# Reordered vector, gather and transpose queues in a fused language-model tower

## The edit

VectorE, GpSimd and the sync queue do the same operations in another order. On VectorE, the scaling of a norm tile (layer_norm) comes after the statistics of the next tile, finish(b, 0) comes ahead of xn_lo(n, 3) and of add_taps(m, 3), and finish(b, 1) ahead of silu(m, 3). On GpSimd each layer_rstd comes ahead of an h_lo and a gather_z, and the four residual gathers come after the taps of tile (m + 1, 1). On the sync queue, the turning of h tiles 2 and 3 comes behind the stores of output tiles 0 and 1. layer_norm of tiles 2 and 3 waits for xn_lo instead of xn_hi of the tile two before.

```diff
--- before.py
+++ after.py
@@ -258,13 +258,13 @@
                 turn_h(1, t)
             for n in range(1, NB):
                 for t in range(TT):
-                    if n + 1 < NB and t < TT - 1:
+                    if n + 1 < NB and t < 2:
                         turn_h(n + 1, t)
                     turn_xn(n, t)
                 for t in range(TT):
                     store(n - 1, t)
-                    if n + 1 < NB and t == 0:
-                        turn_h(n + 1, TT - 1)
+                    if n + 1 < NB and t < 2:
+                        turn_h(n + 1, t + 2)
             for t in range(TT):
                 store(NB - 1, t)
             for s in range(2):
@@ -383,27 +383,24 @@
                 more = m + 1 < NB
                 if conv:
                     gather_gate(m, 1)
+                layer_rstd(n, 0)
+                if conv:
                     h_lo(m, 0)
                     gather_z(m, 2)
-                layer_rstd(n, 0)
+                layer_rstd(n, 1)
                 if conv:
                     gather_gate(m, 2)
                     h_lo(m, 1)
                     gather_z(m, 3)
-                layer_rstd(n, 1)
+                layer_rstd(n, 2)
                 if conv:
                     gather_taps(m, 3)
-                layer_rstd(n, 2)
+                layer_rstd(n, 3)
                 if conv:
                     gather_gate(m, 3)
                     h_lo(m, 2)
                 if more:
                     gather_z(m + 1, 0)
-                layer_rstd(n, 3)
-                if conv:
-                    for t in range(TT):
-                        gather_residual(m, t)
-                if more:
                     gather_taps(m + 1, 0)
                     gather_gate(m + 1, 0)
                 if conv:
@@ -411,8 +408,11 @@
                 if more:
                     gather_z(m + 1, 1)
                     gather_taps(m + 1, 1)
+                if conv:
+                    for t in range(TT):
+                        gather_residual(m, t)
+                if more:
                     gather_taps(m + 1, 2)
-
 
         @block.scalar
         def _(act):
@@ -617,7 +617,8 @@
             def layer_norm(n, slot, t):
                 dve.wait_ge(rstd_done, TT * n + t + 1)
                 if t >= 2:
-                    dve.wait_ge(xn_hi_done, TT * n + t - 1)
+
+                    dve.wait_ge(xn_lo_done, TT * n + t - 1)
                 nc.vector.tensor_scalar(xn[:, t % 2:t % 2 + 1, :], h1[:, bass.ds(slot + t, 1), :], mv[:, t, 0:1], rstd[:, t:t + 1],
                                         ALU.subtract, ALU.mult).then_inc(xn_done, 1)
 
@@ -684,32 +685,31 @@
                 layer_stats(n, slot_n, 0)
                 if conv:
                     silu(m, 1)
+                layer_stats(n, slot_n, 1)
                 layer_norm(n, slot_n, 0)
                 if conv:
                     gate(m, 1)
-                layer_stats(n, slot_n, 1)
+                layer_stats(n, slot_n, 2)
+                layer_norm(n, slot_n, 1)
                 xn_lo(n, 0)
                 if conv:
                     add_taps(m, 2)
-                layer_norm(n, slot_n, 1)
-                layer_stats(n, slot_n, 2)
+                layer_stats(n, slot_n, 3)
+                layer_norm(n, slot_n, 2)
                 xn_lo(n, 1)
                 if conv:
                     silu(m, 2)
-                layer_norm(n, slot_n, 2)
-                if conv:
                     gate(m, 2)
-                layer_stats(n, slot_n, 3)
+                layer_norm(n, slot_n, 3)
                 xn_lo(n, 2)
-                layer_norm(n, slot_n, 3)
+                finish(b, slot_b, 0)
                 xn_lo(n, 3)
                 if conv:
                     add_taps(m, 3)
-                finish(b, slot_b, 0)
+                finish(b, slot_b, 1)
                 if conv:
                     silu(m, 3)
                     gate(m, 3)
-                finish(b, slot_b, 1)
                 if more:
                     add_taps(m + 1, 0)
                 finish(b, slot_b, 2)
```

## The program it belongs to

```python
hard_emb = emb_table[input_ids]
h = rms_norm(einsum('bsd,ed->bse', rms_norm(hard_emb, norm_weight), proj_weight))
# mixing layer: x = layernorm(h), inner width 1024
x_proj = einsum('btc,dc->btd', x, w_in)
xi, gate = split(x_proj, 2)
xc = depthwise_causal_conv(xi, conv_w, 4 taps) + conv_b
h = h + einsum('btd,cd->btc', silu(xc) * D * silu(gate), w_out)
# feed-forward layer: x = layernorm(h), inner width 2048
u = einsum('bsd,fd->bsf', x, W1)
q = clip(round(u / 0.1), -32768, 32767)
h = h + einsum('bsf,df->bsd', gelu(q * 0.1), W2)
```

## Baseline

| | before |
|---|---|
| median of 3 runs | 1509.21 us (1491.91 to 1516.5) |
| the profiled execution | 1517.66 us, its span 1515.8 us |
| granted TensorE clock, mean | 0.928 |
| TensorE matmul busy | 1295.7 us (85%) |
| VectorE busy | 862.6 us (57%) |
| ScalarE busy | 593.1 us (39%) |
| GpSimd busy | 668.4 us (44%) |
| DMA | 274.38 MB, mean 181 GB/s |

### One profiled run, no edit

How to read it: one execution, slowest core, us unless ns; L and a number is a source line. 1 busy time by engine, 2 the same in 40 slices (tenths; PEclk the granted TensorE clock), 3 DMA queues, 4 the chain that set the end, 5 groups by cost and what they waited for, 6 DMA issues and landing times.

```text
span 1515.8 us, 15583 instructions
## 1 busy us (share of the span) xinstructions
PE 1295.7 (85%) x5682; PEld 571.4 (38%) x5682; DVE 862.6 (57%) x862; ACT 593.1 (39%) x615; POOL 668.4 (44%) x592
## 2 busy tenths in 40 slices
PE   6132688799989898989979898989979898989999
PEld 2011233344434343434434343434434343434444
DVE  2675575475656657484656657484646657372411
ACT  1351441524425162624425162624325162624332
POOL 1673556164453717264454627273454627160100
PEclk8566879999999999999999999999999999999999
DMA  8999879677593939588584949486584929582100
GB/s 319 376 302 140 197 223 230 137 181 216 138 253 100 249 115 253 154 199 217 135 239 112 232 139 244 145 202 213 139 235 112 287 83 250 139 185 64 35 21 28
DMA packets 269131, 274.38 MB, mean 181 GB/s; under 512 B 212403, under 2 KB 212531, under 8 KB 267062
## 3 DMA queue, kind: packets, MB, share of 16 engines
q0 software_dynamic: 51200, 184.57, 39.8%
q1 hardware_dynamic: 217910, 89.57, 29.3%
HBM read 204.08 MB, written 19.67 MB: 148 GB/s over the span
## 4 chain that ended last, share of the span: by engine, by line
PE 49%; POOL 20%; DVE 10%; issue 7%; DMA 6%; ACT 4%; DVEq 3%; SPq 1%; ACTq 0%
PE pf L786 28%; PE py L800 18%; POOL th L335 6%; DVE zbuf L593 4%; POOL zbuf L295 4%; POOL tapbuf L295 3%; POOL rstd L341 3%; POOL gbuf L295 3%; DMA xn_t<-act 3%; DVEq L612 2%; PE pm L771 2%; DVE zbuf L604 2%; DVE zbuf L598 2%; DMA tapbuf<-tap_rows,ids 1%; ACT act L481 1%
## 5 line engine op out<-in xcount | busy, mean ns | idle before, releaser
L800 PE MATMUL py<-w2t,a_t 128*128 128x512 f16 x2048 | 480.0, 398 | 90.4 <-DVE out_sb L637 90.4
L786 PE MATMUL pf<-xn_t,w1t 128*128 128x512 f16 x2048 | 452.9, 384 | 39.5 <-DMA xn_t<-act 28.6
L771 PE MATMUL pm<-wot,h_t 128*128 128x512 f16 x1536 | 344.7, 387 | 73.1 <-DMA h_t<-th 66.0
L295 POOL DMA_INDIRECT tapbuf<-tap_rows,ids x192 | 235.7, 1228 | 276.2 <-DVE zbuf L593 227.8
L800 PEld LDWEIGHTS py<-w2t,a_t 128*128 128x128 f16 x2048 | 207.2, 102 | 360.6 <-DVE out_sb L637 97.3
L786 PEld LDWEIGHTS pf<-xn_t,w1t 128*128 128x128 f16 x2048 | 201.9, 99 | 287.8 <-issue 39.6
L631 DVE TENSOR_TENSOR a_t<-act,a_t 128x1024 f16<-128x1024 f32 x128 | 156.7, 1224 | 265.9 <-ACT act L481 265.9
L593 DVE TENSOR_TENSOR zbuf<-zbuf,tapbuf 128x1024 f32<-128x1024 f32 x192 | 250.9, 1307 | 79.1 <-DMA tapbuf<-tap_rows,ids 73.0
L771 PEld LDWEIGHTS pm<-wot,h_t 128*128 128x128 f16 x1536 | 151.3, 99 | 264.4 <-issue 47.5
L295 POOL DMA_INDIRECT gbuf<-gate_rows,ids x64 | 69.7, 1089 | 323.0 <-DVE zbuf L604 313.9
L472 ACT ACTIVATE a_t<-pf 128x1024 int16<-128x1024 f32 x128 | 131.0, 1023 | 184.3 <-PE pf L786 184.3
(11 more groups left out here) (62 smaller groups left out, 383.2 us busy)
## 6 DMA issues: line engine op xcount, KB each, us to landing
out_dram<-out_sb SPq DMA_DIRECT2D x64, 256.0 KB, 6.2
a_t<-in_L_ffn_W_dram SPq DMA_DIRECT2D x8, 1024.0 KB, 10.6
w2t<-in_L_attn_w_in_dram SPq DMA_DIRECT2D x4, 1024.0 KB, 15.0
tapbuf<-tap_rows,ids POOLq DMA_INDIRECT x192, 6.9
h<-in_L_attn_conv_w_dram SPq DMA_DIRECT2D x1, 2048.0 KB, 15.7
a_t<-in_L_attn_w_out_dram SPq DMA_DIRECT2D x2, 1024.0 KB, 23.4
h_t<-th SPq DMA_TRANSPOSE x128, 5.3
xn_t<-act SPq DMA_TRANSPOSE x128, 6.2
```

Source lines behind the costliest of these rows:

```text
L295: nc.gpsimd.indirect_dma_start(out=dst, out_offset=None, in_=table, in_offset=bass.IndirectOffsetOnAxis(ap=ids[:, lag, g:g + 1], axis=0)). ...
L771: mm = nc.tensor.matmul(pm[t % 2][:, :], h_t[:, s, k, t * P:(t + 1) * P], wot[:, w, k, :], start=(k == 0 and s == w), stop=(k == KI - 1 an ...
L786: mm = nc.tensor.matmul(pf[p % 2][:, j, :], w1t[:, w, k, cols], xn_t[:, s, k, :], start=(k == 0 and w == s), stop=(k == KD - 1 and (w, s) ...
L800: mm = nc.tensor.matmul(py[t % 2][:, :], a_t[:, s, k, tile], w2t[:, w, k, :], start=(k == 0 and s == w), stop=(k == KF - 1 and (s, w) == p ...
```

## Timing with the edit

The edit saved 8.0% of the run time.

| | before | after |
|---|---|---|
| median | 1503.61 us (1491.91 to 1516.5, 4 runs) | 1380.58 us (1377.1 to 1400.27, 4 runs) |
| ratio to before, 95% interval | | 0.920 (0.911 to 0.929) |
| span of the profiled execution | 1515.8 us | 1378.1 us |
| mean granted TensorE clock | 0.928 | 0.959 |

The new order is faster by 8.0%, 123 us between the medians. The ratio is over the fast runs alone and leaves out the 1400.27 us of after, so it differs a little from that of the medians. The page of after: busy times, the granted clock in 40 slices, and the three groups of TensorE's block work (busy us, mean ns | idle before, releaser).

What follows compares the result with a forecast made beforehand. TensorE was taken to bound the loop over blocks; 1509 us less 90.4 us of 14 bank waits and 27 us of slow restarts gave 1392 us, range 1374 to 1428.

Steps and rivals of the forecast that it cites:

- The sum: Whole kernel: from 1509 us, less 90.4 us of 14 bank waits and 27 us of slow restarts, leaves 1392 us.
- The restart term: Second pair of down tiles after each stop: 15.87 us against 13.98, 1.9 us more, 14 x 1.9 = 27 us.
- one place only: TensorE stands still only between second and third down tile, awaiting a py bank freed by finish(b, 0); 90.4 us in 14.
- The times of the norm chain: VectorE, block shown: last scaling moves from 762.14 to near 755 us, finish near 757, so the third tile needs no wait.
- the reason given: GpSimd: the last scaling runs at 762.14 us because each reciprocal root stands behind a lower-half subtraction and a gather.
- what each part brings: VectorE, stop of 7.63 us: moving finish alone starts it some 4 us earlier; the rest must come from the norm chain.
- slack: Stores, the turning of h tiles 2 and 3 and residual gathers move into time with several microseconds to spare.
- The danger I had named: VectorE and GpSimd hold each other up, or gathers land late: a 7 to 9 us stall before up, about 1500 us.

## Afterwards

### Why the prediction came out right, and where a step of it was wrong

**The main cause is where the output tile stands in VectorE's list.** Before, TensorE stopped once in each of 14 blocks, 90.4 us in all, for a psum bank that VectorE's finish of output tile 0 frees, and it ran 33.0 us longer after these stops at the lower clock. With finish of tiles 0 and 1 moved ahead and nothing else, the kernel took 1411.1 us, 0.943 (0.935 to 0.950) of before; the whole change gives 0.920 (0.911 to 0.929).

**The sum held, in part by luck.** The forecast was 1392 us, from a before of 1509.2 us less 90.4 us of waits and a slow restart of 1.9 us in each of 14 blocks. Measured were 1380.6 us. The waits fell to 3.3 us. The restart term was sized by one block, which was among the milder ones: the 14 together cost 33.0 us, 2.4 each, and not 27. Before measured 1503.6 us in the runs beside after, 5.6 less than the sum started from. And the prediction had TensorE stand still in one place only, where the first block of before had a second stop, of 8.38 us ahead of the up phase, which with its slow restart made 9.8 us; it was gone in after, and the sum had no term for it. Against these stand 3.3 us of waits for the bank, 1.7 us of one slow restart and 2.7 us of longer waits for ScalarE that stayed or came.

**The clock.** The granted clock was 0.58 in the 4.6 us behind a stop of 7.63 us, between its levels of 1.2 and 2.4 GHz, and 1.00 in the same place once the stop was gone. The Trainium skill, in "TensorE: Matmul & The Clock Gate", section "HAM oscillation — how this bites in real kernels", describes a kernel that waits again and again and pays a cold restart after each wait; this case's 14 restarts, 1.3 to 3.0 us each, agree with it. With finish moved alone the waits came to about 1.0 us, and none had a restart behind it.

**The times of the norm chain held.** I put the last norm scaling near 755 us in the block shown, 29 us after the start of mix, and finish near 757, 31 us after it; in the new kernel they came at 28.5 and 29.6 us, ahead of the 34.7 at which the bank is wanted. With the norm order alone the scaling was as early, at 28.3 us. But the reason given, that the roots stand behind subtractions and gathers, is half of it: with finish and the roots moved and VectorE's statistics in their old order the last scaling came at 32.9 us, and the kernel took 1634.2 us, 1.083 (1.070 to 1.095) of before. GpSimd then stood still ahead of the roots, 134.9 us in 49 waits for statistics against 54.8 us in 7 with finish moved alone, and the gathers behind them went out late.

**Wrong: what each part brings.** The prediction said that moving finish alone starts it some 4 us earlier, and that the rest of a stop of 7.6 us has to come from the norm chain, the statistics, reciprocal roots and scalings of the four norm tiles. With finish moved alone it started 35.0 us after the start of mix, against 41.6 in the block shown before, and what remained of the stop was about 1.0 us in 11 of 14 blocks, 16.8 us in all, with no slow restart. Three sizes were off. The move brings 5.0 us and not 4: finish had stood 5.5 us behind the start of the last scaling and then stood 0.5, for the taps (3.73 us) were not all that stood between, but also the low part of the fourth xn tile, 0.69 us with 0.69 us of waiting ahead of it. The block I read was a bad one, with a stop of 7.63 us and a scaling 1.6 us later than in that run; 10 of the 14 stops were 6.07 to 6.09 us. And I had not asked what a part does to the restart, which was gone with the short stops and did not shrink in proportion to them. With the norm order alone the kernel took 1493.3 us, 0.986 (0.975 to 0.998) of before, and little or no gain by the medians: the taps still stood ahead of finish, and 58.4 us of waits for the bank were left.

**Wrong: that the late gathers and stores are merely harmless.** The prediction only gave them slack. With finish and norm moved, but the residual gathers and the sync queue as before, the kernel took 1464.2 us (1427 to 1487), more than with finish moved alone. TensorE then waited ahead of the up phase for turned xn tiles, 77.9 us in 6 waits against one of 21.7 us in after; in the block read closely the DMA engines were full. The danger I had named, that the stop comes back ahead of the up phase with transfers landing late, is what that kernel does in 5 of its blocks; the two other parts of the change together remove it. With the sync queue alone put back the whole change took 1439.2 us, 0.961 (0.953 to 0.968) of before. With the residual gathers alone put back it took 1442.6 us, but its runs went from 1391.5 to 1464.9, so that part is likely and not settled. All this holds once the norm chain is moved: with finish moved alone the same old gathers and queue went with 1411.1 us.

**Open.** No kernel had finish, residual gathers and sync queue moved with the norm chain as before, so whether the norm chain is needed for the last 2.3 points wasn't tried. What of the DMA engines makes a turned tile late there, the order in which they serve the two queues or the turning itself, was not isolated either.

### What to carry to other kernels

Where a double-buffered psum bank stops TensorE, first look for the instruction that frees it in its engine's program order: if its data were ready long before, moving it up can be worth the stop and the slow restart behind it, as here. Once TensorE no longer stops, the same transfers have less time: list which DMAs must land before the next phase and put every other gather, here the residual rows, behind them, and in a queue of turning transfers put those first that are wanted first. Before an operation is moved up in its list, see that its data will be there, as GpSimd's roots, moved up without VectorE's statistics, waited and held back every gather behind them. Parts act on each other, here the norm chain with the gathers and the queue, so test a part also by taking it out of the whole.

### What the runs showed of the hardware that I had not expected

**Stops of about 1 us left the clock up.** With finish moved alone, 14 stops of 0.17 to 2.60 us were all followed by a full-speed pair of down tiles, 13.99 us. Between these and the long ones the length alone did not decide. In the kernel with the norm order alone, stops of 2.63 and 2.97 us were followed by a pair of 15.67 us, but stops of 3.00 and 3.54 us by one of 13.99, and in after a stop of 2.51 us was followed by a down tile of 8.77 us where 7.08 is full speed. All stops of 5.8 us and more, with the norm order alone and before, cost 1.3 us or more behind them.

**A VectorE operation with two SBUF inputs that begins under GpSimd's subtraction ends only behind it.** From the pages of before and of after:

```profile
L626 DVE SCALAR_TENSOR_TENSOR act<-act 128x512 f16<-128x512 f32 x64 | 94.3, 1473 | 15.2 <-ACT act L468 15.2
L598 DVE SCALAR_TENSOR_TENSOR zbuf<-th,zbuf 128x1024 f32<-128x1024 f32 x64 | 94.5, 1476 | 13.1 <-ACT th L458 13.1
```

```profile
L598 DVE SCALAR_TENSOR_TENSOR zbuf<-th,zbuf 128x1024 f32<-128x1024 f32 x64 | 78.4, 1225 | 13.0 <-ACT th L458 13.0
...
L627 DVE SCALAR_TENSOR_TENSOR act<-act 128x512 f16<-128x512 f32 x64 | 45.2, 707 | 58.0 <-ACT act L468 58.0
```

The same 128 instructions take 65 us less after the reorder. Before, many of them began during GpSimd's subtraction of 2.1 us and ended just after it:

```profile
757.70 2.14 POOL L335 TENSOR_TENSOR th<-zbuf,th 128x1024 f16<-128x1024 f32 x1
...
757.97 2.43 DVE L626 SCALAR_TENSOR_TENSOR act<-act 128x512 f16<-128x512 f32 x1
```

From 200 us on, 28 instructions of the first group and 14 of the second took 2.4 us, and each of them began during such a subtraction. The next operation of the first group, at 763.38 us with no subtraction beside it, took 0.69 us. The Trainium skill, in "SBUF — State Buffer", section "SBUF: two separate sides", says that a VectorE instruction with two SBUF inputs and a GpSimd instruction that reads SBUF share a port pair under an exclusive lock, and that the one which starts second fully blocks; the 2.43 us beside 0.69 agree. It was not what set the time: with finish moved alone the two groups still took 94.0 and 94.5 us, and most of the gain was there.

**Full DMA engines can move little.** In the kernel with finish and norm moved but gathers and queue as before, the busy share of the DMA engines was 1.14 at 167 GB/s in one stretch of 5 us, and 10 us later 1.05 at 356 GB/s. The busy share alone does not say how fast waiting transfers are worked off; which kind of transfer slows them was not isolated.
